# A bias row moved from a VectorE add into a tile's PSUM group on TensorE

## The edit

TensorE opens each tile's bank with a product of a row of ones (one row of contraction) and the bias row; both chunks of the mixing product add to it. VectorE's bias add is gone, and the add of the bank now waits for the load of the tile of `x` itself.

```diff
                     def mix_tile(m):
                         wait(pe, s_xr, m - 1)
+                        pe.matmul(psum[:, TILE_BANK[m % 2], 0:D], ones[0:1, :], bias_all[0:1, :], start=True, stop=False)
                         for c in range(DC):
-                            pe.matmul(psum[:, TILE_BANK[m % 2], 0:D], xn_all[:, c, m * P:(m + 1) * P], mixed[:, c, :], start=(c == 0), stop=False)
+                            pe.matmul(psum[:, TILE_BANK[m % 2], 0:D], xn_all[:, c, m * P:(m + 1) * P], mixed[:, c, :], start=False, stop=False)
...
-                    def add_bias(m):
-                        wait(v, s_pin[m % 2], 16 * (m // 2 + 1))
-                        dve.done(v.tensor_tensor(xs[:, m % XS, :], xs[:, m % XS, :], bias_all, ALU.add))
-
                     def add_sums(m):
                         wait(v, s_placed, 2 * m + 2)
-                        dve.wait()
+                        wait(v, s_pin[m % 2], 16 * (m // 2 + 1))
                         v.tensor_tensor(xs[:, m % XS, :], xs[:, m % XS, :], psum[:, TILE_BANK[m % 2], 0:D], ALU.add).then_inc(s_xr, 1)
...
                         beside(k, 3)
-                        if 2 <= k and k % 2 == 0 and (k - 2) // 2 < NT:
-                            add_bias((k - 2) // 2)
                         if 2 <= k < HALVES + 2 and k % 2 == 1:
                             add_sums((k - 3) // 2)
```

## The computation

```python
xn = _layernorm(x)
# attention: alpha per edge, summed by destination node
agg = segment_sum(xn[src] * alpha[:, None], dst)
gnn = agg @ W_fc.T + b_fc
# mixing: k, v normalised per head, dots = k^T v per head
mix = (q @ dots / N) @ w_out.T + b_out
x = x + gnn + mix
# experts: softmax gate, argmax, capacity, relu MLP with b1, b2, scaled by the gate
x = x + ffn(_layernorm(x))
```

## Baseline

| | us |
|---|---|
| time, median of 3 | 2039.17 |
| the profiled execution's own time | 2038.58 |
| its span | 2036.4 |
| VectorE busy, whole span | 1481.4 (73%) |
| TensorE matmul busy, whole span | 1767.3 (87%) |
| third stage, from 1225 to 1275: TensorE / VectorE busy | 43.61 / 44.09 |
| third stage, from 1375 to 1425: TensorE / VectorE busy | 43.44 / 47.44 |
| bias add (L2229), each of 49, median | 0.418 |

### Its profile

One profiled execution on the slowest core, in us unless ns is written; L12 is line 12 of the kernel. 1 busy time (PEld: TensorE's weight loads), 2 busy tenths in 40 slices (PEclk: granted clock), 3 DMA queues, 4 the chain that ended last, 5 costly groups with the idle time before them and its releaser, 6 DMA issues. The chain is left out here.

```text
span 2036.4 us, 44350 instructions
## 1 busy us (share of the span) xinstructions
PE 1767.3 (87%) x11821; PEld 1227.4 (60%) x11821; DVE 1481.4 (73%) x6553; ACT 737.3 (36%) x3546; POOL 1149.1 (56%) x1187
## 2 busy tenths in 40 slices
PE   8888888888888888888888778888888599999996
PEld 4335555555555555555555545555555499999996
DVE  7757888787878787878788778999999333333333
ACT  4333444444444444444444301111222133333332
POOL 0017777777777777777777367666664322222222
PEclk9997989999999998999999779999999699999998
DMA  7768888888999998999998699999996876566550
GB/s 239 232 211 251 259 258 258 256 259 263 286 278 285 282 281 277 289 283 285 283 285 276 129 305 311 314 321 324 340 332 228 295 260 196 198 200 200 198 174 24
DMA packets 296641, 520.44 MB, mean 256 GB/s; under 512 B 71540, under 2 KB 208406, under 8 KB 296256
## 3 DMA queue, kind: packets, MB, share of 16 engines
q1 hardware_dynamic: 222256, 293.35, 43.9%
q0 software_dynamic: 74128, 224.16, 36.6%
HBM read 399.76 MB, written 121.21 MB: 256 GB/s over the span
## 5 line engine op out<-in xcount | busy, mean ns | idle before, releaser
L339 POOL DMA_INDIRECT pool_mem<-node_tab,edges x592 | 568.8, 961 | 318.1 <-issue 176.4
L1837 POOL DMA_INDIRECT main<-node_tab,edges x230 | 225.9, 982 | 156.1 <-issue 85.8
L630 PE MATMUL psum<-main 32*128 32x258 f32 x1568 | 205.8, 438 | 83.4 <-DVE main L747 80.6
L339 POOL DMA_INDIRECT main<-node_tab,edges x192 | 189.1, 985 | 58.5 <-issue 57.0
L2885 POOL DMA_INDIRECT out_dram<-pool_mem x56 | 56.9, 1017 | 279.4 <-DVE pool_mem L2983 279.4
L2915 PEld LDWEIGHTS psum<-pool_mem,main 128*128 128x128 f32 x1792 | 211.1, 194 | 3.3 <-issue 0.5
L2915 PE MATMUL psum<-pool_mem,main 128*128 128x128 f32 x1792 | 211.5, 277 | 0.1
L663 PE MATMUL psum<-wkvT,main 128*128 128x512 f32 x392 | 192.1, 614 | 20.9 <-ACT main L574 20.8
L640 PE MATMUL psum<-pool_mem,ident 128*128 128x258 f32 x592 | 200.8, 469 | 8.6 <-DMA pool_mem<-node_tab,edges 8.3
L570 ACT ACTIVATE main<-main 128x64 f32<-128x64 f32 x784 | 197.9, 335 | 24.4 <-DVE main L792 23.1
L2973 DVE TENSOR_TENSOR pool_mem<-psum,pool_mem 128x256 f32<-128x256 f32 x56 | 23.8, 424 | 250.1 <-PE psum L2924 250.1
(11 more groups left out here) (290 smaller groups left out, 3308.5 us busy)
## 6 DMA issues: line engine op xcount, KB each, us to landing
main<-in_L_ffn_w_dram SPq DMA_DIRECT2D x64, 1024.0 KB, 5.5
main<-kept_rows SPq DMA_DIRECT2D x64, 768.0 KB
kept_rows<-pool_mem SPq DMA_DIRECT2D x48, 768.0 KB, 5.9
main<-kept_rows SPq DMA_DIRECT2D x34, 640.0 KB
kept_rows<-pool_mem SPq DMA_DIRECT2D x26, 640.0 KB, 5.1
node_tab<-pool_mem SPq DMA_DIRECT2D x49, 258.0 KB, 3.6
main<-proj_t SPq DMA_DIRECT2D x392, 32.2 KB
kept_rows<-main SPq DMA_DIRECT2D x16, 768.0 KB, 5.9
```

The source lines that it names most:

```text
L339: g.indirect_dma_start(source_rows(k, u, ZW + D), None, node_tab, bass.IndirectOffsetOnAxis(ap=edges[:, 0, HALF * k + u:HALF * k + u + 1], ...
L630: mm = pe.matmul(psum[:, Z_BANK[q], 0:ZW], hot_T[h][rows_q, j * P:(j + 1) * P], t_win[rows_q, h, :], start=True, stop=(pair in BY_VECTOR), ...
L1837: g.indirect_dma_start(rows_g(k)[:, u - keep_of(k), 0:n], None, node_tab, bass.IndirectOffsetOnAxis(ap=edges[:, 0, HALF * k + u:HALF * k + ...
```

## Measured

Slower: a run takes 0.63% more time than it did.

The changed kernel took 2055.14 us, the median of four runs (2053.54 to 2062.91), against 2041.18 us before: a ratio of 1.0063, 95% interval 1.0034 to 1.0092, about 13 us slower. That is more than the forecast of 2041.5 us, and outside its range.

A forecast was written before the change was run, and what follows sets the result against it. The prediction took VectorE as the bound late in the third stage, TensorE close behind. Its terms, +9 - 5 + 2.5 = about +6 us, were put at +2.5 for TensorE's gaps, giving 2041.5 us, range 2030 to 2050.

The forecast's parts named there:

- VectorE was the bound late in the stage: Late in the third stage VectorE was the bound, 48.2 of 50 us busy, with TensorE close behind at 43.9.
- TensorE's added 0.55 us: In a tight third-stage tile, TensorE's added 0.55 us arrive as a VectorE wait: about 0.5 us lost per tile.
- one more product of 256 columns: Each third-stage tile's added TensorE product costs about 0.55 us despite its single-row contraction: 27 us in all, 18 late.
- 14 of the last 32 tiles: Tiles in the last 250 us of the third stage where VectorE's saved 0.34 us stands: 5 us gained.
- a loss of 9 us in the other 18: Roughly 18 of the last 32 third-stage tiles, turned and routed too, lose about 0.5 us each: 9 us.
- VectorE's side is worth up to 11 us: Late third stage: removed adds save at most 32 x 0.34 = 11 us; gained in full, 2028 us; over 0.5% faster: 0.13.
- The first 16, forecast at 2.5 us: First 150 us of the third stage: half of 5 us counted as loss, since late gathers absorb some.
- a loss of about 6 us shrinks to 2.5: Over the third stage, about +6 us at full strength was put at +2.5, part being caught up in TensorE's gaps.

## Afterwards

### Why the prediction was wrong

**The main cause.** The kernel is about 13 us slower (ratio 1.0063) because TensorE, which had only about 12% of room late in the third stage, got a product ahead of each tile's mixing product that takes 0.62 us there, 30 us in 49 tiles, and because VectorE needs the table look-ups of the next edges, from which it weighs them, and these stand behind the product in TensorE's order. (The mixing product is the old one that opened a tile's PSUM bank; the placements then add the edges' sums to it.) With the product added alone, of zeros, and VectorE's bias add kept, the ratio was 1.0079; with the add removed and no product, it was 0.9990 (0.9974 to 1.0006).

Of the 0.62 us, 0.44 are left when the product is made over all 128 rows, as identity times bias. The other 0.18 us, 9 us in 49 tiles, go with one more switch of height in TensorE's order. The look-ups are 64 rows high and the mixing product 128; a product of 64 or 128 rows between them leaves one switch, as before the change, and one of 1 or 32 rows makes two. From the start of the look-ups to the placement of the sums, TensorE's added time was 0.44 us at 128 rows, 0.45 at 64, 0.63 at 32 and 0.62 with one row. The kernels' ratios were 1.0008, 1.0038, 1.0063 and 1.0063.

The Trainium skill, "TensorEngine Tiling (Array Packing)", section "Key Properties", says that changing the tiling mode drains TensorE. The traces agree: a gap of 0.33 us stands ahead of the mixing product's weights behind one, 32 and 64 rows and is gone behind 128.

**That VectorE was the bound late in the stage, with TensorE close behind: right.** VectorE was 48.20 of 50 us busy and TensorE 43.89 in the window from 1425 us; after, 43.12 and 47.84. From 1375 us, where the clock was 1.00 after the change, they were level, 45.19 and 45.49.

**That TensorE's added 0.55 us come back as a wait of VectorE, about 0.5 us lost in a tight tile: right in mechanism.** In one such place a tile's period went from 7.41 to 7.91 us, and VectorE's wait for the look-ups went from 0.3 to 15.6 us between 1325 and 1575 us.

**That one more product of 256 columns costs about 0.55 us, one row or not: mis-sized.** It was 0.62 us. The time of the mixing product's four instructions, all 128 rows high, was taken for a product of one row, and the added switch was left out. The 0.07 us per tile are 3.4 us by themselves. The form over 128 rows, for which the estimate was made, cost 0.44 us.

**That 14 of the last 32 tiles gain the 0.34 us that VectorE saves, 5 us to set against a loss of 9 us in the other 18, and that VectorE's side is worth up to 11 us: wrong, and with the next point the step that failed.** With the add removed and nothing put on TensorE, the ratio was 0.9990, about 2 us, and at most 5 us by the interval. In that kernel VectorE began to wait for the look-ups, 11 times and 3.2 us where it had been once and 0.3 us. The last 33 tiles together lost 10.7 us in the profiled executions, where the forecast had 4 us for the last 32. The first 16, forecast at 2.5 us, lost 4.5, of which 1.3 were there at the first tile's add.

**That a loss of about 6 us shrinks to 2.5, as TensorE's gaps take some of it in: wrong.** The gaps did take in much, but that was already in the 6 us: of 18 us of added products in the last 250 us the forecast had charged only 9. From 1176 us to each kernel's last add (window, busy times of TensorE's matmuls, its weight loads, VectorE, ScalarE and GpSimd, clock, DMA), before and then after:

```profile
1176.00:1575.00 399.00, 344.10 (x3442) 214.45 (x3442) 364.53 (x2104) 76.66 (x194) 251.71 (x255) 0.95 0.91 311
```

```profile
1176.00:1590.00 414.00, 377.07 (x3540) 229.54 (x3540) 354.85 (x2061) 76.30 (x193) 250.93 (x257) 0.94 0.90 302
```

TensorE's busy time grew by 33.0 us, 30 of them the products. Its time without a matmul fell from 54.9 us (399 - 344.1) to 36.9 us (414 - 377.1); its waits for VectorE's one-hot rows alone fell from 52.3 to 31.7 us. So 18 us were taken in and 15 us stayed, against 15.2 us by which the stage's last add came later.

**The clock, which the prediction left out.** The levels are 2.4 and 1.2 GHz, so by these rows TensorE ran at the lower one for about 40 us before (2 x 0.05 x 399) and 50 us after (2 x 0.06 x 414); summed over windows of 2 us, where rounding matters less, it is 39 and 48 us. At the lower level the mixing product of one tile took 2.08 us, elsewhere 1.13. So where TensorE is the bound about half of the time at the low clock is lost, and the 9 or 10 us more are worth up to 5 us; the busy time grew by about 3 us more than the products'. Two windows of the changed kernel show it:

```profile
1425.00:1430.00 5.00, 5.00 (x20) 2.37 (x22) 3.54 (x25) 0.00 (x0) 0.00 (x0) 0.50 0.87 311
1430.00:1435.00 5.00, 4.68 (x52) 2.83 (x46) 4.16 (x27) 1.24 (x3) 2.72 (x3) 0.83 0.53 174
```

They follow a pause of TensorE of 1.76 us, waiting for VectorE's one-hot rows until 1424.18. With the product over 128 rows, and a pause of 1.85 us until 1425.68, the same windows are:

```profile
1425.00:1430.00 5.00, 4.32 (x22) 2.89 (x22) 4.63 (x30) 0.00 (x0) 0.91 (x1) 0.66 0.98 354
1430.00:1435.00 5.00, 4.53 (x60) 2.89 (x58) 4.66 (x29) 1.35 (x3) 2.84 (x3) 1.00 0.68 229
```

At the low clock TensorE is busy for all 5.00 us and VectorE for 3.54. Over the 10 us TensorE was at the lower level 3.3 us longer with one row (clocks of 0.50 and 0.83 against 0.66 and 1.00).

**What stays open.** The rows are of one execution each. The 11 us between the product of one row and the one over 128 rows have two sources that came together in these runs and weren't separated: the switch (0.18 us x 49 = 9 us, if none is taken in) and the clock. The mean clock over all runs was 0.926 with one row, 0.926 with 32, 0.927 with 64, 0.924 with one row and 16 columns, and 0.930 over 128 rows, against 0.928 before the change. The 0.004 between one row and 128 are some 16 us at the lower level (2 x 0.004 x 2050), so up to 8 us. Two comparisons suggest that the clock has a part, though their intervals overlap: the product of 16 columns, with only 0.32 us added, was slower than the one over 128 rows with 0.44 us (1.0038 against 1.0008), and so was the one over 64 rows with 0.45 us (1.0038). Why the form over 128 rows got more of the high clock no run shows.

### What to carry to other kernels

Before an add moves from a 96% busy VectorE to TensorE, look at how busy TensorE is in the same stretch, and at whose result VectorE takes next: at 88% it had too little room for 0.62 us per tile, and removing the add alone gave only 2 us. A small product between large ones is costed by the switches of height that it adds as well as by its columns; where it must be there, try the rows of a neighbour (128 rows of identity times the bias: ratio 1.0008, one row of ones: 1.0063). Even so, no form with the product was faster than the kernel that left the add on VectorE.

### What the runs showed of the hardware beyond that

- A product of one row and one of 32 rows cost the same, ratio 1.0063 both and 0.62 to 0.63 us a tile. One of 64 rows, with look-ups of 64 rows ahead of it, took 0.45 us and one of 128 rows 0.44 us.
- The weight loads' idle 0.33 us ahead of the mixing product did not tell the price: it stood there at 64 rows and not at 128, and both took the same time on TensorE.
- Cut to 16 of its 256 columns, the one-row product still took 0.32 us of a tile, half of its 0.62 us.
- One execution of the kernel with 16 columns took 2072.88 us, where the other ten took 2045.40 to 2057.62. Its profile has TensorE at the lower clock, 0.50, from 1270 to 1325 us, though busy for 5.00 of 5 us in every window of it. What held it there wasn't tried.
